# Adjacency blocks stored closed in HBM, and loads issued from two engines

## What was changed

`adj` and `adj_t` as whole matrices in HBM (row pitch 8 KB) are replaced by two flat arrays. `upper` holds, piece after piece, the `adj` block and the `adj_t` block of each pair; `lower` holds the lower blocks in the order in which they are loaded. Each transfer then reads one contiguous run of 128 x w elements. The sizes and destinations of the transfers are as before. SyncE still issues the `adj` pieces; the 24 transposed pieces are issued by ScalarE, six before its first computation and one at each step of its loop over the units.

```diff
+def upper_pieces(N):
+    T = N // P
+    return [(m, lo, hi) for m in range(T) for lo, hi in
+            (((m * P, N // 2), (N // 2, N)) if m < T // 2 else ((m * P, N),))]
+
+def lower_pieces(N):
+    T = N // P
+    return [(m, p * N // 2, min(m * P, (p + 1) * N // 2)) for p in range(2) for m in range(1 + p * T // 2, T)]
...
+        def rows_of(src, at, w):
+            return src[at:at + P * w].rearrange("(p w) -> p w", w=w)
...
             def load_row(m, q):
-                sp.dma_start(Wt[:, m, lo:hi], adj[m * P:(m + 1) * P, lo:hi]).then_inc(w_in[m][q], 16)
-                at = row_at(m) - m * P
-                sp.dma_start(Kt[:, at + lo:at + hi], adj_t[m * P:(m + 1) * P, lo:hi]).then_inc(w_in[m][q], 16)
+                i = [j for j, piece in enumerate(UPPER) if piece[0] == m][q]
+                lo, hi = UPPER[i][1:]
+                w, src = hi - lo, sum(2 * P * (b - a) for _, a, b in UPPER[:i])
+                sp.dma_start(Wt[:, m, lo:hi], rows_of(upper, src, w)).then_inc(w_in[m][q], 16)
...
-                sp.dma_start(Wt[:, m, lo:hi], adj[m * P:(m + 1) * P, lo:hi]).then_inc(lower_in[m][p], 16)
+                src = sum(P * (b - a) for _, a, b in LOWER[:LOWER.index((m, lo, hi))])
+                sp.dma_start(Wt[:, m, lo:hi], rows_of(lower, src, hi - lo)).then_inc(lower_in[m][p], 16)
...
+            transposed = [(i, m, lo, hi) for i, (m, lo, hi) in enumerate(UPPER)]
+            def load_transposed(i, m, lo, hi):
+                w, q = hi - lo, i - [p[0] for p in UPPER].index(m)
+                src = sum(2 * P * (b - a) for _, a, b in UPPER[:i]) + P * w
+                at = row_at(m) - m * P
+                act.dma_start(Kt[:, at + lo:at + hi], rows_of(upper, src, w)).then_inc(w_in[m][q], 16)
+
+            for piece in transposed[:6]:
+                load_transposed(*piece)
             act.wait_ge(u_split, 3)
...
             for u in range(NU):
                 if u + AHEAD < NU:
                     gate(u + AHEAD)
+                if u + 6 < len(transposed):
+                    load_transposed(*transposed[u + 6])
```

More of the change, by code:

```diff
@@ L16, with adjacency_mixer @@
 LN_EPS = 1e-5
-def adjacency_mixer(nc, x, adj, adj_t, U, w_scale, W, bias, gamma, beta, out):
+U_RANK = 16
+def upper_pieces(N):
[5 more added lines that the diff above has]
+    return [(m, p * N // 2, min(m * P, (p + 1) * N // 2)) for p in range(2) for m in range(1 + p * T // 2, T)]
+def adjacency_mixer(nc, x, upper, lower, U, w_scale, W, bias, gamma, beta, out):
     fp32, bf16 = mybir.dt.float32, mybir.dt.bfloat16
@@ L23, in adjacency_mixer @@
     AX = mybir.AxisListType
-    N = adj.shape[0]
-    T = N // P
+    T = U.shape[1] // U_RANK
+    N = T * P
     C = x.shape[1] // T
-    R = U.shape[1] // T
+    R = U_RANK
     L = W.shape[1] // C
@@ L265, in left_parts @@
             return dst, u_part[:, :, m:m + 1, :].broadcast_to([P, T, hi - lo, R])
+        def rows_of(src, at, w):
+            return src[at:at + P * w].rearrange("(p w) -> p w", w=w)
+        UPPER = upper_pieces(N)
+        LOWER = lower_pieces(N)
         @block.sync
@@ L269, in load_row @@
             def load_row(m, q):
-                lo, hi = m * P, N
-                if m < SPLIT_ROWS:
-                    lo, hi = (lo, N // 2) if q == 0 else (N // 2, N)
-                sp.dma_start(Wt[:, m, lo:hi], adj[m * P:(m + 1) * P, lo:hi]).then_inc(w_in[m][q], 16)
-                at = row_at(m) - m * P
-                sp.dma_start(Kt[:, at + lo:at + hi], adj_t[m * P:(m + 1) * P, lo:hi]).then_inc(w_in[m][q], 16)
+                i = [j for j, piece in enumerate(UPPER) if piece[0] == m][q]
+                lo, hi = UPPER[i][1:]
+                w, src = hi - lo, sum(2 * P * (b - a) for _, a, b in UPPER[:i])
+                sp.dma_start(Wt[:, m, lo:hi], rows_of(upper, src, w)).then_inc(w_in[m][q], 16)
             sp.dma_start(u_in, U.rearrange("p (t r) -> p t r", t=T)).then_inc(u_loaded, 16)
@@ L826, with piece_by_piece @@
     }
-    cores = [{"x": by_partition(x[b]), "adj": np.ascontiguousarray(adj[b]), "adj_t": np.ascontiguousarray(adj[b].T), **shared}
+    def piece_by_piece(arrays, pieces):
+        return np.concatenate([a[m * P:(m + 1) * P, lo:hi].reshape(-1) for m, lo, hi in pieces for a in arrays])
+    N = adj.shape[1]
+    cores = [{"x": by_partition(x[b]), "upper": piece_by_piece((adj[b], adj[b].T), upper_pieces(N)),
+              "lower": piece_by_piece((adj[b],), lower_pieces(N)), **shared}
              for b in range(CORES)]
```

## The program it belongs to

```python
h = relu(layernorm(x))
Ws = 0.5 * (adj + adj.T);  A = sigmoid(U @ U.T);  K = Ws * A
d = rsqrt(max(K.sum(-1), 1e-12))
x = x + w_scale * ((K * d[:, None] * d[None, :]) @ h)
h = relu(layernorm(x));  h0 = h
for l in range(3):
    y = adj.T @ (h @ W[l]) + b[l] + h
    h = relu(layernorm(y) * gamma[l] + beta[l])
out = x + h
```

## Baseline

| what | value |
|---|---|
| time, median of 3 runs | 207.08 us (205.81 to 207.21) |
| profiled execution, span of the slowest core (6) | 203.8 us |
| spans of cores 0 to 7 | 194.1, 198.6, 202.1, 199.0, 198.8, 203.6, 203.8, 197.4 us |
| TensorE, VectorE, ScalarE, GpSimd busy | 78%, 50%, 27%, 23% |
| DMA queue q1, all 16 engines | 50.2% of the span, 27.27 MB |

### Profiler output for the unedited kernel

One profiled execution on the slowest core, in us unless ns is written; L12 is line 12 of the kernel. 1 busy time (PEld: TensorE's weight loads), 2 busy tenths in 40 slices (PEclk: granted clock), 3 DMA queues, 4 the chain that ended last, 5 costly groups with the idle time before them and its releaser, 6 DMA issues.

```text
span 203.8 us, 3047 instructions; the slowest of 8 cores (194.1 to 203.8 us)
## 1 busy us (share of the span) xinstructions
PE 160.0 (78%) x848; PEld 72.3 (35%) x848; DVE 101.3 (50%) x385; ACT 54.8 (27%) x137; POOL 46.2 (23%) x47
## 2 busy tenths in 40 slices
PE   0362227575498859999999999999999999999930
PEld 0330002212354334553553334343334344446620
DVE  2926381971776159863627203445403544505773
ACT  0573213243267635983111001111001011011000
POOL 2035310340524335235033000303000303000422
PEclk9999999579799979999999999999999999999996
DMA  4999999999899998299996000000000000000020
GB/s 97 163 284 219 232 252 233 177 245 209 250 153 216 312 339 274 67 281 301 371 344 253 2 0 0 0 3 0 0 0 0 0 3 2 0 0 3 0 77 26
DMA packets 12064, 27.46 MB, mean 135 GB/s; under 512 B 1808, under 2 KB 5136, under 8 KB 12048
## 3 DMA queue, kind: packets, MB, share of 16 engines
q1 hardware_dynamic: 12048, 27.27, 50.2%
HBM read 26.74 MB, written 0.52 MB: 134 GB/s over the span
## 4 chain that ended last, share of the span: by engine, by line
PE 60%; SPq 25%; DMA 9%; DVE 2%; issue 2%; POOLq 1%; ACT 0%; DVEq 0%; ACTq 0%
PE acc L384 38%; SPq L276 14%; SPq L274 10%; DMA k_upper<-adj_t 9%; PE acc L345 7%; PE turned L330 4%; PE gates L384 3%; PE turned L366 3%; PE acc L348 3%; PE gates L319 1%; PE turned L364 1%; POOLq L108 1%; DVE gates L622 0%; DVE k_upper L675 0%; DVE k_upper L579 0%
## 5 line engine op out<-in xcount | busy, mean ns | idle before, releaser
L384 PE MATMUL acc<-adjacency,k_upper 128*64 128x512 f32 (+1 forms) x384 | 77.2, 558 | 0.0
L384 PEld LDWEIGHTS acc<-adjacency,k_upper 128*64 128x64 f32 x384 | 27.8, 137 | 45.0 <-issue 42.7
L319 PE MATMUL gates<-u_right,u_left 128*128 128x512 bf16 (+3 forms) x40 | 16.9, 428 | 27.2 <-DVE k_upper L579 26.8
L569 DVE TENSOR_TENSOR k_upper<-k_upper,adjacency 128x512 f32<-128x512 f32 (+3 forms) x29 | 18.9, 650 | 26.8 <-DMA k_upper<-adj_t 26.8
L454 ACT ACTIVATE gates<-gates 128x512 f32<-128x512 f32 (+3 forms) x40 | 20.9, 524 | 32.3 <-PE gates L319 32.1
L547 POOL TENSOR_TENSOR rstd<-variance,minus_half 128x8 f32<-128x8 f32 (+1 forms) x7 | 12.1, 1730 | 75.4 <-DVE variance L615 71.2
L579 DVE SCALAR_TENSOR_TENSOR k_upper<-k_upper,gates 128x512 f32<-128x512 f32 (+3 forms) x40 | 23.6, 601 | 3.7 <-POOL k_upper L521 3.0
L675 DVE SCALAR_TENSOR_TENSOR k_upper<-turned,k_upper 128x64 f32<-128x64 f32 x48 | 7.5, 221 | 35.6 <-PE turned L366 35.5
L348 PE MATMUL acc<-k_upper,degree_h 128*64 128x512 f32 (+3 forms) x80 | 24.8, 620 | 0.0
L521 POOL TENSOR_TENSOR k_upper<-k_upper,adjacency 128x512 f32<-128x512 f32 x11 | 16.9, 1544 | 32.8 <-DMA k_upper<-adj_t 32.8
L461 ACT ACTIVATE adjacency<-turned 128x512 f32<-128x512 f32 (+3 forms) x36 | 18.7, 524 | 8.3 <-PE turned L330 7.8
(11 more groups left out here) (65 smaller groups left out, 121.6 us busy)
## 6 DMA issues: line engine op xcount, KB each, us to landing
adjacency<-adj SPq DMA_DIRECT2D x18, 512.0 KB, 12.1
k_upper<-adj_t SPq DMA_DIRECT2D x10, 512.0 KB, 20.3
adjacency<-adj SPq DMA_DIRECT2D x4, 448.0 KB, 12.1
adjacency<-adj SPq DMA_DIRECT2D x4, 384.0 KB, 13.1
adjacency<-adj SPq DMA_DIRECT2D x4, 320.0 KB, 12.7
adjacency<-adj SPq DMA_DIRECT2D x4, 256.0 KB, 11.3
k_upper<-adj_t SPq DMA_DIRECT2D x2, 448.0 KB, 17.2
k_upper<-adj_t SPq DMA_DIRECT2D x2, 384.0 KB, 18.3
```

Source lines behind the costliest of these rows:

```text
L319: nc.tensor.matmul(gates[:, u % GATES, 0:unit_cols(m, c)], ul[:, m * P:(m + 1) * P], ur[:, n0:n0 + unit_cols(m, c)], start=True, stop=True ...
L384: m = nc.tensor.matmul(acc_of(n)[a * C:(a + 1) * C, :], h[l][:, j * C:(j + 1) * C], Wt[:, j, c * CH + k0 * P:c * CH + k1 * P], start=(j == ...
L569: nc.vector.tensor_tensor(Kt[:, at:at + n], Kt[:, at:at + n], Wt[:, m, lo:lo + n], ALU.add).then_inc(summed, 1)
```

## On the chip

Change in run time: -7.9%.

| | before | with the change |
|---|---|---|
| time, median | 207.15 us (205.81 to 207.47, 4 runs) | 190.14 us (189.88 to 190.61, 4 runs) |
| ratio to before, 95% interval | | 0.921 (0.917 to 0.924) |
| profiled execution, slowest core | 203.8 us (core 6) | 188.3 us (core 0) |
| fastest core | 194.1 us | 185.8 us |
| GB/s from 10 to 60 us, mean of the 8 cores | 242 (226 to 289) | 318 (314 to 322) |

The time fell by 17 us, and the cores drew together: 9.7 us lay between them, now 2.5 us. These are the stretches of core 0 after the change, the counterpart of the earlier trace rows; the columns are the same.

The account below looks back on a forecast made before the run. Transfers were taken to bound the kernel until about 72 us; the upper triangle arriving at about 62 us was to take 8 us off 207.1, giving 199 us, range 190 to 208 us.

Parts of the forecast that it names:

- main mechanism: In the transfers from HBM: turning reads with an 8 KB pitch into closed runs was expected to shorten the slow packets.
- The transfers bound the first stage, and an occupied DMA engine has no fixed rate: Until about 72 us: DMA engines occupied 95 to 99% moved 212 to 242 GB/s, on core 0 315 and 324.
- The rate would rise to 285 GB/s and the upper triangle be in at 62 us: Upper triangle's transfers: 17.8 MB takes 72 us at about 245 GB/s, about 62 us at 285.
- The sum: Forecast arithmetic: upper triangle in at about 62 instead of 72 us, worth 8 us off 207.1, giving 199 us.
- Ten us earlier data would give 8 us: Work after 72 us: TensorE's 30.4 us in 32 us can only partly begin earlier, so the gain is 8 us.
- The cap of 9.7 us: Whole kernel: core 0's span of 194.1 us against 203.8 us makes the better rate worth up to 9.7 us.
- The second issuer adds nothing, as the DMA engines are full: Issue of transposed pieces: a second issuer by itself adds no DMA engine and removes no gap.
- ScalarE held at its issues as SyncE was, which would give 211 us: 18 issues between sigmoids, 27 us in all; half unhidden at unchanged rate gives about 211 us; slower by over 1%: 0.16.

## Afterwards

### Why the prediction was right in its main mechanism and too small in its size

**The main cause.** The kernel became 17 us faster (ratio 0.921, 0.917 to 0.924) because the DMA engines read HBM with a row pitch of 8 KB before and without it after. With the pitch set to 9 KB and nothing else changed the kernel took 187.15 us against 205.22 us on the same chip (ratio 0.911), and its cores moved 321 GB/s from 10 to 60 us where they had moved 242. With closed blocks (each transfer reads one contiguous run) and SyncE as the one issuer it was 185.69 us and 323 GB/s. The rates (mean of 8 cores, 10 to 60 us) and the ratios rise and fall together, except among the last three kernels, whose rates lie hardly further apart than two measurements of one kernel:

| kernel | GB/s | ratio to before |
|---|---|---|
| before | 242 | 1 |
| 8 KB pitch, two issuers | 277 | 0.969 |
| 8,448-byte pitch, one issuer | 311 | 0.930 |
| closed blocks, two issuers (the change) | 318, again 322 | 0.921, again 0.919 |
| 9 KB pitch, one issuer | 321 | 0.911 |
| closed blocks, one issuer | 323 | 0.906 |

The Trainium skill, "DMA: Bandwidth & Descriptors", section "Latency and other measured facts", tells the same of far larger pitches: copies of 128 partitions between tensors in HBM fell from 207 GB/s at a pitch of 512 KiB to 103 at 4 MiB, and a pad of 4 KiB brought the rate back; that channels of HBM are hit in step is called an inference there. Here a pitch of 8 KB was enough, and the trace agrees that a pad cures it. Of small pads the page has 192 bytes without effect at 4 MiB; here, at another pitch, 256 bytes brought most of the rate back (311 of 321 GB/s).

**The transfers bound the first stage, and an occupied DMA engine has no fixed rate.** Right. The share of the slowest core lay at 0.97 to 1.00 over 10 to 60 us in all these kernels, while its rate went from 227 GB/s before to 321 with the change.

**The rate would rise to 285 GB/s and the upper triangle be in at 62 us.** Too low; this is the first term that was mis-sized. I had bounded the new rate by the fastest core of before, which moved 315 GB/s in one stretch and 289 over 10 to 60 us. That core read with the same bad pitch: it was no measure of the healthy state. All cores came to 314 to 322 GB/s. The two moments were off as well. The sum took 72 us before from some 245 GB/s, but the slowest core moved 227 GB/s from 10 to 60 us; a wait on the chain of work ended at 72 us, while its last piece of the upper triangle landed at 84.5 us. With the change it landed at 68.2 us. Both moments were forecast too early, by 12.5 and 6 us; between them lie 16.3 us instead of 10.

**Ten us earlier data would give 8 us.** Too low as well; the second term. The cap of 9.7 us was the distance between the slowest and the fastest core of before, again a core with the same fault. I also took TensorE's 30.4 us of work behind 72 us as partly unmovable. It moved: from 10 to 60 us the slowest core had TensorE busy for 26.7 us before and 35.9 us after, and the layers began at 89.07 instead of 104.56 us, 15.5 us earlier for data that was complete 16.3 us earlier. The stage behind took 99.2 us before and after.

**The second issuer adds nothing, as the DMA engines are full.** Wrong for the old pitch: occupied engines did not exclude a gain. It changes no part of the sum for this change. With the old pitch and two issuers the kernel gained 3.1% (199.18 against 205.22 us), as the rate rose to 277 GB/s. With closed blocks it gained nothing, and the kernel with one issuer had the lower ratio (0.906, 0.896 to 0.917, against 0.921, 0.917 to 0.924, and 0.919, 0.912 to 0.925, in the change's two measurements). The intervals touch, and they are from different chips, so a small cost is likely and not shown. Two differences in the traces could be the price. The first gates came at 11.4 us with one issuer and at 14.8 and 12.7 us with two. But in the second measurement of the change the cores had them at 12.3 to 14.7 us and still began the layers within 0.6 us of each other, and making ScalarE's first issues wait until U, the input of the gates, had landed left the first gates at 12.9 us and the time at 188.48 us (187.96 without the wait). The other is that a pair is of use only when both its halves are in: the first sum of a pair began at 11.0 us with one issuer and at 13.5 us with two on the second chip, and the pairs were complete 1.4 to 3 us later up to the middle of the triangle. That fits, and no run tested it alone. The Trainium skill, "DMA: Bandwidth & Descriptors", section "Issuing engines are not separate DMA queues", says that a second issuing engine saves issue time alone, since all run on the same 16 DMA engines; with closed blocks the trace agrees that no rate is gained (318 and 322 GB/s with two issuers, 323 with one), with the 8 KB pitch it does not (277 with two, 242 with one).

**ScalarE held at its issues as SyncE was, which would give 211 us.** Did not happen. Its 24 issues took 0.37 us in the median and 1.4 us at most, against 1.5 us in the median for SyncE's before. The first six stood in one row and took 4.25 us together. The others are spaced out by the loop over the units, which is the likely reason for the short holds; no run tested it.

### What to carry to other kernels

Where the DMA engines are occupied all the time, look at the GB/s beside the share: if the rate swings between cores and stretches (144 to 324 GB/s here), packets are slow in some of them, and the layout in HBM is a thing to try early. A pad behind each row tries it with nothing in the kernel changed but the pitch, and was worth almost as much as closed blocks. When sizing such a gain, do not cap it by the best core of a run that has the same fault, and take the moment at which data is complete from the landing of the last transfer, not from one wait in the chain. Measure each part of a two-part change alone: here the second part was at best of no use once the layout was right.

### What the runs showed of the hardware

- A pitch of 8 KB over 128 partitions, with pieces of 0.5 to 4 KB in each row, held the eight cores at a mean of 185 GB/s from 30 to 40 us with DMA shares of 0.88 to 1.00; with a pitch of 9 KB it was 331 GB/s in the same 10 us.
- A pad of 256 bytes restored 311 GB/s, one of 1 KB 321 GB/s.
- With the bad pitch, two issuing queues moved 277 GB/s where one moved 242; with closed blocks two moved 318 and 322 GB/s in two measurements, and one 323.
- Under the bad pitch the cores differed (226 to 289 GB/s from 10 to 60 us). Without it they lay within 3% of each other (314 to 322 in the change).
- Two queues at the same rate completed most of their pairs of transfers later than one: the twelfth of 24 pairs at 43.0 us against 41.1 us, the last at 64.0 against 64.5 us (median of the cores, closed blocks).
